# Second attention of a vision tower: each token tile normalised and multiplied between the sums of the next

## The edit

The order of three engines changes. TensorE goes from "all sums, all turns, then products with scores between them" to "sums of tile i, then turn, queries/keys and values of tile i - 1" with all scores (`sims`) at the end. VectorE takes statistics and variances of each tile right behind its sums, normalises it behind the first half of the next tile's rows, and adds the value bias there. ScalarE takes a Sqrt for each tile, then all Silus of queries/keys, then all Silus of values. The queries/keys of the four tiles get PSUM space of their own, and the values move to another part of SBUF.

```diff
--- before.py
+++ after.py
@@ -243,7 +243,7 @@
         z = at(2048, NT, P)
         qz = at(2560, NT, P)
         kz = at(3072, NT, P)
-        v1 = at(3584, NT, D)
+        v1 = wall[:, 8 * W1:8 * W1 + NT * D].rearrange("p (i d) -> p i d", i=NT)
         sc = at(5632, NT, P)
         pT = at(5120, NT, P)
         m1 = sb("m1", [P, NT])
@@ -343,16 +343,18 @@
 
 
         BY_VECTOR, BY_TENSOR = (0, 1, 4, 5), (2, 3, 6, 7)
-        adds = [(0, 0), (0, 1), (0, 4), (0, 5)]
-        for i in range(1, NT):
-            adds += [(i, 0), (i, 1), (i - 1, K0), (i, 4), (i, 5)]
-        adds += [(NT - 1, K0)]
+        adds = [(i, k) for i in range(NT) for k in (*BY_VECTOR, K0)]
+
 
         finals = [(i + m, k) for i in range(0, NT, 2) for k in range(K1) for m in range(2)]
 
         def added(i, k):
 
             return 1 + adds.index((i, k))
+
+        def z_bank(i):
+
+            return ps[2 + i // 3][:, tile(i % 3)]
 
         def diag(i, n):
 
@@ -533,12 +535,15 @@
                 nc.scalar.activation(std[:, tiles], mv[:, tiles, 1], ACT.Sqrt).then_inc(std_ready, 1)
 
             all_tiles = slice(0, NT)
+            def row_turned(n, i, bank):
+                act.wait_ge(T_mm, n * NT + i + 1)
+                nc.scalar.activation(aT[:, :, tile(i)], ps[bank][:, 0:KD * P].rearrange("p (k t) -> p k t", k=KD),
+                                     ACT.Copy).then_inc(T_sb, 1)
+
             def rows_turned(n, bank):
 
                 for i in range(NT):
-                    act.wait_ge(T_mm, n * NT + i + 1)
-                    nc.scalar.activation(aT[:, :, tile(i)], ps[bank(i)][:, 0:KD * P].rearrange("p (k t) -> p k t", k=KD),
-                                         ACT.Copy).then_inc(T_sb, 1)
+                    row_turned(n, i, bank(i))
 
             roots(1, all_tiles)
             roots(2, all_tiles)
@@ -619,11 +624,13 @@
                     nc.scalar.activation(diag(i, n), ident, ACT.Copy, scale=wt8[:, i, k:k + 1]).then_inc(diag_ready, 1)
             act.wait_ge(s_res, NT)
             act.dma_start(b2_bc, b2.partition_broadcast(P)).then_inc(b2_in, 16)
-            roots(4, all_tiles)
-            rows_turned(3, lambda i: i % 2)
+            for i in range(NT):
+                roots(4 + i, slice(i, i + 1))
+                row_turned(3, i, i % 2)
             for i in range(NT):
                 act.wait_ge(z_mm, i + 1)
-                nc.scalar.activation(z[:, i, :], ps[2 + i % 2][:, 0:P], ACT.Silu, bias=z_cols[:, 0:1]).then_inc(z_ready, 1)
+                nc.scalar.activation(z[:, i, :], z_bank(i), ACT.Silu, bias=z_cols[:, 0:1]).then_inc(z_ready, 1)
+            for i in range(NT):
                 act.wait_ge(vb_ready, i + 1)
                 nc.scalar.activation(v1[:, i, :], v1[:, i, :], ACT.Silu).then_inc(v1_ready, 1)
             for i in range(NT):
@@ -631,7 +638,7 @@
                 act.wait_ge(nm_ready, i + 1)
                 nc.scalar.activation(sc[:, i, :], sc[:, i, :], ACT.Exp, bias=m1[:, one],
                                      accum_out=s1[:, one]).then_inc(p_done, 1)
-            roots(5, all_tiles)
+            roots(8, all_tiles)
             rows_turned(4, lambda i: 4 + i % 2)
             act.wait_ge(nm1_ready, 1)
             for i in range(NT):
@@ -903,28 +910,27 @@
             keep_clock(7)
             keep_clock(7)
             pe.wait_ge(s_res, NT)
-            for i in range(NT):
-                combine(i)
-            for i in range(NT):
+            def queries_values(i):
                 turn1(3, i, i % 2)
-            for i in range(NT):
-                b = i % 2
                 pe.wait_ge(T_sb, 3 * NT + i + 1)
-                if i >= 2:
-                    pe.wait_ge(z_ready, i - 1)
                 for k in range(KD):
-                    ins = nc.tensor.matmul(ps[2 + b][:, 0:P], wqk_sb[:, tile(k)], aT[:, k, tile(i)],
+                    ins = nc.tensor.matmul(z_bank(i), wqk_sb[:, tile(k)], aT[:, k, tile(i)],
                                            start=(k == 0), stop=(k == KD - 1))
                 ins.then_inc(z_mm, 1)
                 if i >= 2:
                     pe.wait_ge(vb_ready, i - 1)
                 for k in range(KD):
-                    ins = nc.tensor.matmul(ps[4 + b][:, 0:D], aT[:, k, tile(i)], wv_sb[:, k * D:(k + 1) * D],
+                    ins = nc.tensor.matmul(ps[4 + i % 2][:, 0:D], aT[:, k, tile(i)], wv_sb[:, k * D:(k + 1) * D],
                                            start=(k == 0), stop=(k == KD - 1))
                 ins.then_inc(v1_mm, 1)
-                if i:
-                    sims(i - 1)
-            sims(NT - 1)
+
+            combine(0)
+            for i in range(1, NT):
+                combine(i)
+                queries_values(i - 1)
+            queries_values(NT - 1)
+            for i in range(NT):
+                sims(i)
             for i in range(NT):
                 pe.wait_ge(p_done, i + 1)
                 if i >= 2:
@@ -1271,21 +1277,32 @@
                 dve.wait_ge(h2_ready, added(i, BY_VECTOR[-1]))
                 V.tensor_tensor(h[:, i, :], ps[4 + i][:, 0:D], h[:, i, :], ALU.add).then_inc(h2_ready, 1)
 
+            def tile_stats(i):
+                combined(i)
+                dve.wait_ge(h2_ready, added(i, K0))
+                link(stats_of(i, h[:, i, :]))
+                variances(slice(i, i + 1))
+
+            def tile_normed(i):
+                reciprocals(4 + i, slice(i, i + 1))
+                normed(i)
+
+            def value_bias(i):
+                dve.wait_ge(v1_mm, i + 1)
+                V.tensor_tensor(v1[:, i, :], ps[4 + i % 2][:, 0:D], bv1_bc[:, :], ALU.add).then_inc(vb_ready, 1)
+
             half_weighted(0, 0)
             half_weighted(0, 1)
+            tile_stats(0)
             for i in range(1, NT):
                 half_weighted(i, 0)
-                combined(i - 1)
+                tile_normed(i - 1)
+                if i >= 2:
+                    value_bias(i - 2)
                 half_weighted(i, 1)
-                dve.wait_ge(h2_ready, added(i - 1, K0))
-                stats_of(i - 1, h[:, i - 1, :])
-            combined(NT - 1)
-            dve.wait_ge(h2_ready, added(NT - 1, K0))
-            link(stats_of(NT - 1, h[:, NT - 1, :]))
-            variances(all_tiles)
-            reciprocals(4, all_tiles)
-            for i in range(NT):
-                normed(i)
+                tile_stats(i)
+            value_bias(NT - 2)
+            tile_normed(NT - 1)
 
             def score(i):
                 one = slice(i, i + 1)
@@ -1301,10 +1318,9 @@
                 for m, dst in enumerate((qz, kz)):
                     V.tensor_scalar(dst[:, i, :], z[:, i, :], z_cols[:, 1 + m:2 + m], z_cols[:, 3 + m:4 + m],
                                     ALU.mult, ALU.add).then_inc(qk1_ready, 1)
-                dve.wait_ge(v1_mm, i + 1)
-                V.tensor_tensor(v1[:, i, :], ps[4 + i % 2][:, 0:D], bv1_bc[:, :], ALU.add).then_inc(vb_ready, 1)
                 if i:
                     score(i - 1)
+            value_bias(NT - 1)
             score(NT - 1)
 
             def add_attention(i):
@@ -1328,7 +1344,7 @@
             dve.wait_ge(o_added, NT)
             link(stats_of(NT - 1, h[:, NT - 1, :]))
             variances(all_tiles)
-            reciprocals(5, all_tiles)
+            reciprocals(8, all_tiles)
             for i in range(NT):
                 normed(i)
             dve.wait_ge(log1_mm, 1)
```

## What the kernel has to compute

```python
contrib = y[safe] * (flat_w * valid)[:, None]
routed = jax.ops.segment_sum(contrib, tok, num_segments=T)      # 8 expert rows for each token
h = h + routed + silu(sg) * su @ ws_down

x = (h - mean(h)) / sqrt(var(h) + 1e-5)                         # layernorm of each token
qk = swish(x @ Wqk + bqk)                                       # 256 -> 128
v = swish(x @ Wv + bv)                                          # 256 -> 256
q, k = qk * gamma[0] + beta[0], qk * gamma[1] + beta[1]
sim = q @ k.T * 256 ** -0.5 + bias                              # inside chunks of 128 tokens, causal
h = h + softmax(sim) @ v
```

## Baseline

| | |
|---|---|
| median of three runs | 440.18 us (438.96 to 440.19) |
| the profiled execution: its time, its span | 438.42 us, 436.6 us |
| mean granted TensorE clock in it | 0.917 |
| TensorE matmul, busy share of the span | 87% |
| VectorE, busy share | 48% |
| ScalarE, busy share | 37% |

### Profiler output for the unedited kernel

One profiled execution on the slowest core, in us unless ns is written; L12 is line 12 of the kernel. 1 busy time (PEld: TensorE's weight loads), 2 busy tenths in 40 slices (PEclk: granted clock), 3 DMA queues, 4 the chain that ended last, 5 costly groups with the idle time before them and its releaser, 6 DMA issues.

```text
span 436.6 us, 7606 instructions
## 1 busy us (share of the span) xinstructions
PE 381.9 (87%) x2372; PEld 332.0 (76%) x2372; DVE 209.2 (48%) x621; ACT 163.1 (37%) x555; POOL 170.2 (39%) x173
## 2 busy tenths in 40 slices
PE   8399988589999999999999967774699999999980
PEld 7258875469989889999999835643499999999970
DVE  1976985945677885444444438566011111010103
ACT  1159993533232233333333341622053232324220
POOL 4230000067777775444444400000766464644110
PEclk9599998869999999999999998855599999999996
DMA  7999992027999999999701184001799999998404
GB/s 239 372 326 271 266 264 79 1 59 223 306 299 292 289 307 304 294 295 307 210 30 34 36 317 163 2 1 48 245 359 420 392 342 295 338 324 297 158 0 145
DMA packets 45924, 97.69 MB, mean 224 GB/s; under 512 B 8980, under 2 KB 28403, under 8 KB 41918
## 3 DMA queue, kind: packets, MB, share of 16 engines
q1 hardware_dynamic: 32802, 50.68, 39.4%
q0 software_dynamic: 10736, 43.49, 28.9%
q10 hardware_dynamic: 2348, 3.05, 2.0%
HBM read 86.01 MB, written 16.27 MB: 234 GB/s over the span
## 4 chain that ended last, share of the span: by engine, by line
PE 76%; DVE 10%; DMA 6%; issue 3%; ACT 3%; POOL 1%; SPq 0%; DVEq 0%; POOLq 0%
PE bank L759 20%; PE bank L976 13%; PE bank L765 12%; PE bank L986 12%; PE bank L730 6%; DMA wall<-y 2%; PE bank L694 2%; PE bank L665 2%; PE bank L828 2%; PE bank L899 1%; PE bank L676 1%; DVE pool L1156 1%; DMA wall<-rows,tok 1%; PE bank L713 1%; ACT bank L568 1%
## 5 line engine op out<-in xcount | busy, mean ns | idle before, releaser
L759 PE MATMUL bank<-xTs_all,wall 128*128 (+1 forms) x768 | 97.1, 276 | 0.8 <-issue 0.7
L759 PEld LDWEIGHTS bank<-xTs_all,wall 128*128 128x128 f32 x768 | 93.6, 192 | 4.4 <-issue 2.7
L450 POOL DMA_INDIRECT y<-yb,row x64 | 64.5, 1007 | 52.1 <-DVE yb L1211 44.4
L765 PE MATMUL bank<-wall,hid 128*128 128x256 f32 x256 | 65.7, 380 | 0.4 <-DVE yb L1211 0.4
L445 POOL DMA_INDIRECT pool<-rows,tok x32 | 32.7, 1022 | 73.4 <-DVE tok L1180 63.9
L652 ACT ACTIVATE pool<-bank,b1j 128x128 f32<-128x128 f32 x120 | 34.2, 369 | 66.1 <-PE bank L976 66.1
L976 PE MATMUL bank<-pool,wall 128*128 128x128 f32 x480 | 58.0, 281 | 1.0 <-DVE pool L1397 1.0
L976 PEld LDWEIGHTS bank<-pool,wall 128*128 128x128 f32 x480 | 56.6, 197 | 1.6 <-issue 1.6
L590 ACT ACTIVATE pool<-bank 64x128 f32<-64x128 f32 x68 | 18.3, 269 | 105.1 <-PE bank L759 105.1
L986 PE MATMUL bank<-wall,pool 128*128 128x256 f32 x240 | 54.1, 379 | 0.0
L1410 DVE SCALAR_TENSOR_TENSOR pool<-bank,pool 128x256 f32<-128x256 f32 x15 | 6.4, 424 | 90.3 <-PE bank L986 90.3
(11 more groups left out here) (217 smaller groups left out, 466.2 us busy)
## 6 DMA issues: line engine op xcount, KB each, us to landing
wall<-gate_up SPq DMA_DIRECT2D x64, 384.0 KB
wall<-down SPq DMA_DIRECT2D x64, 96.0 KB
y<-pool SPq DMA_DIRECT2D x1, 4096.0 KB
wall<-down SPq DMA_DIRECT2D x64, 64.0 KB
pool<-y SPq DMA_DIRECT2D x6, 512.0 KB, 10.7
wall<-down SPq DMA_DIRECT2D x64, 32.0 KB
rows<-a ACTq DMA_DIRECT2D x2, 512.0 KB, 2.9
y<-yb,row POOLq DMA_INDIRECT x64, 6.4
```

The lines of the kernel that those rows point to most:

```text
L450: pool_e.indirect_dma_start(y0, bass.IndirectOffsetOnAxis(row0[:, e:e + 1], 0), yb[:, e % YB, :], None, bounds_check=T * K0 - 1, oob_is_er ...
L759: ins = nc.tensor.matmul(ps[bank][:, tile(m)], gu[:, lo:lo + P], xT[k], start=(k == 0), stop=(k == KD - 1))
L765: ins = nc.tensor.matmul(ps[bank][:, 0:D], hid[:, u, tile(k)], dn[:, k * D:(k + 1) * D], start=(k == 0), stop=(k == 1))
```

## Measured

Change in run time: +0.66%.

The changed kernel takes 442.11 us (median of 16 runs, 440.53 to 444.59) against 439.48 us for the kernel before in the same series (437.84 to 441.45). The ratio is 1.0066, with a 95% interval of 1.0047 to 1.0086: 2.9 us slower. The profiled execution took 441.4 us, against 438.42.

The account below looks back on a forecast made before the run. The prediction took TensorE's sums, then the path to the second attention's first Exp, as the chain: 4.9 us lost less 1.6 won is 3.3, taken as 3.0 later, so 443.2 us, range 441.0 to 445.6.

Parts of the forecast that it names:

- Rounds of tiles 0 and 1 ahead of the last sum: On TensorE, turn, copy and products of tiles 0 and 1 before tile 3's sums: 2.45 us each, 4.9 us later.
- Part of the old sums ran at a lower clock: On TensorE's sums: they may now be shorter, so the loss was taken as 3.0 us instead of 3.3.
- Nothing hides the rounds: At the first feed-forward's sums on TensorE: already the chain, so the moved rounds delay the last sum by the full 4.9 us.
- The gain behind the last sum: Last sum to first Silu 5.5 us against 6.1, first Silu to first Exp 7.1 against 8.1: 1.6 us won.
- the value bias of the last tile holds up the Exp table load: At the end of VectorE's loop: last value Silu and Exp table load wait for the fourth bias; three of 0.34 us leave.
- The sum: From the sums to the first Exp: 4.9 us lost less 1.6 won, 3.3 us later, taken as 3.0.
- The other side: In the attention: evenly fed TensorE keeps 2.4 GHz, all given back, 440.0 us; chances: within 0.3% 0.14, faster 0.07.

## Review

### Why the prediction was right

The forecast was 443.2 us, 3.0 slower; 442.11 was measured, 2.9 us slower by the ratio.

**The main cause.** The change makes the sums, turns and products of one tile wait for those of the tile before, and puts this on the chain of waits (the work that each later step waits for) just where TensorE's clock is low. In both kernels TensorE idles for 3.3 us waiting for the second tile's rows, and then the clock falls. In the changed kernel it was 0.64 from 260 to 265 us and 0.67 from 265 to 270, against 0.70 and 0.95 before. With three filler matmuls (results unused) in that wait and nothing else altered, the clock stayed at 1.00, the chain lost 2.79 us, the first Exp came 2.78 us earlier, and the changed kernel fell from a ratio of 1.0066 to one of 1.0020. The same fillers in the kernel before gave 1.0005 (0.9982 to 1.0028). There they cut the slow half-sum from 2.04 to 1.10 us and did not move VectorE's last addition, as VectorE had weighted rows of tile 2 to add meanwhile. So about two thirds of the loss are the low clock, laid bare by the new order: 2.78 of 3.88 us at the first Exp, and 0.46 of 0.66% in the ratios, whose intervals allow from about a third to all of it.

**Rounds of tiles 0 and 1 ahead of the last sum, at 2.45 us each, put its end off by 4.9 us.** Right in direction, too small. Counted from the second half-sum of tile 1, where the chain begins, the last sum ended at 11.88 us and not at 6.24: 5.64 us later. The round (turn, copy, products) of tile 1 took 2.27 us, less than forecast, as the two product rows of 0.61 and 1.03 us that were added up overlap in time. That of tile 0 took 3.83, and this is the term that was sized wrongly: it was priced at rows of 2.4 GHz.

**"Part of the old sums ran at a lower clock and may now be shorter, so I take 3.0."** The sums did become shorter, by somewhat more than the 0.3 us that was taken off: on the chain they shrank from 6.24 to 5.79 us. But as an account of the clock the step failed, in sign. The low clock now lay on the round of tile 0, which took 1.56 us more than that of tile 1. Taken together the clock was a cost to add and not a credit.

**Nothing hides the rounds, since the sums were already the chain.** True of the changed trace, in which TensorE has the chain from 261.94 to 276.10 us. In the kernel before, the chain of waits also puts all 6.24 us of sums on TensorE, but VectorE's weighted rows held them nearly as tightly: with the half-sum 0.94 us shorter the last addition moved by 0.04. So the prediction let VectorE out of the account. With TensorE's old order, and only VectorE's and ScalarE's normalising tile by tile (the Sqrts ahead of the copies), the first Exp was still 2.17 us late and the kernel took 442.26 us, no better than the changed one. Statistics, variance, reciprocal and normalising of each tile now stand between the weighted rows, and VectorE waits 1.19 us for the half-sum of tile 1. The fillers brought this kernel from a ratio of 1.0074 to 1.0045. So the normalising by tile alone costs as much as the whole change, and TensorE's new order on top of it, which needs it, added nothing to the time that could be measured. The two costs overlap in time, and this is why the sum could come near without the second.

**The gain behind the last sum, 1.6 us.** Well sized: from last sum to first Silu 5.54 us (5.5 forecast, 6.12 before), and from first Silu to first Exp 6.92 (7.1 forecast, 8.12 before). Together 1.78 us. That the value bias of the last tile holds up the Exp table load was right as well: with that one VectorE instruction moved ahead, the kernel gave back 2.1 us between the first Silu and the end of the attention, and a ratio of 1.0034.

**The sum.** The terms forecast 4.9 - 1.6 = 3.3 us, taken as 3.0. Measured from the second half-sum they are 5.64 - 1.78 = 3.86, and the first Exp was 3.88 us late. Up to the end of the span the loss shrinks to 3.29 us (439.6 - 261.94 against 436.6 - 262.23), and the ratio gives 2.9. The granted clock was higher in part of that stretch (0.79 from 290 to 295 us, against 0.50 before), but no run shows that this is the reason. So the path was forecast rightly, and that 2.9 met 3.0 so closely was luck: a cost that was too small met a return that was not in the sum.

**The other side, a clock kept at 2.4 GHz through the attention.** It did not come about: from 285 to 290 us the granted clock was 0.53, against 0.50. It was higher just ahead of that, 1.00 from 270 to 285 us against 0.73, 0.93 and 0.75 in the kernel before.

**What stays open.** Not every median follows the first Exp. The kernel with only the normalising by tile (Sqrts ahead) had it 2.0 us earlier than the changed kernel and was no faster. The stretches behind the Exp differ between traces, with the clock in them, and no run took that apart. No run shows either why the low clock lasted longer in the changed kernel (0.67 from 265 to 270 us, against 0.95). Moving the value products behind the last turn was to bring 2.5 to 3.2 us and brought nothing; low clock took 1.18 us of that in the sum of tile 2 (3.19 us against 2.01) and 1.37 in the products of the last round. What is left with the clock kept in the changed kernel, 1.10 us at the first Exp and 0.20% in the ratio, fits the order alone. Two rounds at full clock and shorter sums put the end of the last sum 2.86 us later (9.10 against 6.24), and 1.78 us is won behind it.

### What to carry to other kernels

Before interleaving, ask whether the engine that takes the new work has slack where the work is put. Here the products came from a stretch in which they hid behind VectorE and ScalarE, and went to one in which TensorE was the chain. Look also at the granted clock behind TensorE's last long wait, and price the products at the rate of that stretch: 1.22 and 1.91 us, not 0.71 and 1.03. A reordering can also uncover a slow matmul: the half-sum of 2.04 us cost nothing that could be measured while VectorE had other rows to add, and was the chain in the changed kernel. A reordering on two engines has to be followed on the third: a Sqrt of 0.19 us behind a copy held VectorE for 2.85 us.

### What the runs showed of the hardware

- Three float32 matmuls of 512 columns (2.74 us) in a wait of 3.3 us kept the granted clock at 1.00 from 260 to 270 us in two orders of the kernel, where it had been 0.64 and 0.67, or 0.70 and 0.95. They did not do away with the next fall in the kernel before: the clock was 0.66 from 270 to 275 us, against 0.73 without them.
- Less work on TensorE did not shorten the stretch at the low clock: with the value products taken out from between the sums, the mean clock from 260 to 270 us was 0.66 with and without them, and the sum of tile 2, now lying in that stretch, took 3.19 us against 2.01.
- Sqrt and Copy alternate on ScalarE for four tiles with no table load between them, while the first Silu and the first Exp each cost a load of 1.28 us. The Trainium skill, "ScalarE: Activation LUTs", section "Table sets: the hidden batching unit", says that cheap functions such as copy are in every set; the trace agrees.
